# GpSimd's share of the weight splitting in an eight-core attention and mixture-of-experts kernel, moved to VectorE from the third group on

## The chip, the cores and the metric

The kernel runs on all 8 NeuronCores of one Trainium2 chip, each core on one batch element, with no exchange between them. The time is the device time of one execution in microseconds, that of the slowest core. Times in the rows are microseconds from the start of the profiled core's span.

## What is computed

For each of 8 batch elements (128 rows of 256 features), two layers, each of an attention over a small context and a feed-forward part with routed experts:

```python
x = x + xattn0(layernorm(x), ctx)     # 16 heads of 8
x = x + ffn0(layernorm(x))            # 16 experts of 176 units, top 4, and a shared one of 704
x = x + xattn1(layernorm(x), ctx)     # one head, softmax over the memory tokens
x = x + ffn1(layernorm(x))            # 32 experts of 96 units, top 8

# an expert part, for all experts e and rows n
g = einsum('nh,ehi->eni', h, w_gate)
u = einsum('nh,ehi->eni', h, w_up)
y = einsum('eni,eih->enh', silu(g) * u, w_down)
out = einsum('enh,ne->nh', y, comb)   # comb: the router's weights, 0 for experts not chosen
```

## The kernel before

**Experts as groups.** All experts of a layer are computed for all rows. Their units are laid side by side and cut into groups of 512 units: 7 groups in the first layer (0 to 6, the shared expert among them; group 0 has 448 units), 6 in the second (7 to 12). A group's weights are three blocks of 128 partitions x 1024: gate, up, down. Gate and up are multiplied in two parts each. The high part is a rounding to fp32r (`w_hi`), the low part the rest (`w_lo` = `raw` - `w_hi`), and the product is the sum of high x high, high x low and low x high (L962). The down block is used as it is (L983).

**Pieces.** The two blocks of a group that are split make four pieces of 128 x 512, p = 0 to 3 (0 and 1 gate, 2 and 3 up). `HIGH_BY(j, p)` names the engine that writes the high part of piece p of group j, `LOW_BY(j, p)` the one for the low part. The generator `split` (L309 to L323) goes through the pieces in order: for each of them an engine waits for the weights, copies the high part if that is its own (L319 on VectorE, L412 on ScalarE), and for the low part waits for the high part and subtracts (L322). Each engine has a `Splitter` whose `until(n)` makes its pieces up to n groups (n = 4.5 means the gate pieces of group 4). High parts are ScalarE's but for group 2, where they are VectorE's. Low parts are GpSimd's for groups 0 and 1; behind them pieces 0 to 2 are VectorE's and piece 3 is GpSimd's. `w_lo` lies in the memory of `raw`, so that a low part is written over its own source. Weights come through a ring of six groups; the queue waits for the products of the group six places ahead before it loads over them.

**The order is written by hand**, per engine, each in one queue:
- GpSimd: after the early constants, its low parts one after the other to the end (`low.until(GROUPS)`, L406), with nothing else in between.
- VectorE: 16 maxima of the first attention (L574), then `low.until(2.5)`, the first readout (L582, L583), `low.until(3)`, the second readout. Then the second layer norm and the router. In the expert part of a layer: `gated(first)`, `gated(first + 1)`, then for each further group `low.until(j + 4.5)`, `gated(j + 2)`, `low.until(j + 5)`. `gated` (L695) multiplies silu(gate), the router's weight and the up product. Behind the first layer's last gate come small preparations for the second (L701 to L706), `low.until(10)`, a wait for the last down projection, and the addition of the layer's result to x in two halves (L732). The second layer ends in the same way with L757.
- ScalarE: silu (L496), the copies of the transposed units (L502) and the high parts (L412) between them, up to four groups ahead.
- TensorE: products of group j + 2 (L962), transposes of the gated units of group j + 1 (L972), down projection of group j (L983). Before the products of a block it waits for high and low parts of that block, before L972 for `gated`. Behind the first layer it transposes x (L926), as soon as each half of L732 is done, for the second attention (L1029 and on). ScalarE copies these transposes at L525.

Of the kernel before, what the change touches and what calls it, by code (L numbers as in the profile page):

```python
# [23 lines left out]
P = 128  # L24
# [24 lines left out]
PIECES = SPLIT_BLOCKS * HALVES  # L49
# [30 lines left out]
EARLY_GROUPS = 2  # L80
# [3 lines left out]
BETWEEN = 3  # L84
POOL_AFTER_BLOCKS = (0.5, 1)
HIGH_BY = lambda j, p: "V" if j == EARLY_GROUPS else "A"
LOW_BY = lambda j, p: "P" if j < EARLY_GROUPS or p == PIECES - 1 else "V"


SHORT = FLAT0 - (G0 - 1) * UNITS  # L90
# [28 lines left out]
def count_until(by, who, j, p):  # L119

    return sum(by(a, b) == who for a in range(j + 1) for b in range(PIECES) if (a, b) <= (j, p))
# [19 lines left out]
def program(nc, a, out):  # L141
    with ExitStack() as ctx:
# [148 lines left out]
        def wait_split(eng, j, p, high=True, low=True):  # L291

            for by, done, asked in ((HIGH_BY, hi_done, high), (LOW_BY, lo_done, low)):
                for who in done:
# [4 lines left out]
        def piece(t, j, p, n=1):  # L299

            b, half = divmod(p, HALVES)
            src = {"raw": raw, "hi": w_hi, "lo": w_lo}[t]
            return src[:, j % RING, b, half * PIECE:(half + n) * PIECE]
# [5 lines left out]
        def split(eng, who, copy):  # L309


            for j in range(GROUPS):
                for p in range(PIECES):
                    high_by = HIGH_BY(j, p)
                    if who not in (high_by, LOW_BY(j, p)):
                        continue
                    wait_piece(eng, j, p)
                    if who == high_by:
                        copy(piece("hi", j, p), piece("raw", j, p)).then_inc(hi_done[who], 1)  # L319
                    if who == LOW_BY(j, p):  # L320
                        eng.wait_ge(hi_done[high_by], count_until(HIGH_BY, high_by, j, p))
# [4 lines left out]
        class Splitter:  # L326
# [5 lines left out]
            def until(self, groups):  # L332

                end = min(round(groups * PIECES), GROUPS * PIECES)
                for n in range(self.at, end):
                    j, p = divmod(n, PIECES)
                    if self.who in (HIGH_BY(j, p), LOW_BY(j, p)):
                        next(self.steps)
# [817 lines left out]
```

## Time and profile before

| | |
|---|---|
| median of 3 runs | 114.59 us (114.35 to 114.60) |
| the profiled execution, in all | 114.73 us |
| its span on the slowest core | 112.2 us |
| spans of the other cores | 111.3 to 112.0 us |
| TensorE busy | 105.9 us, 95% |
| VectorE busy | 74.5 us, 67% |
| ScalarE busy | 65.4 us, 58% |
| GpSimd busy | 44.0 us, 39% |

The span runs from the first to the last instruction of a core; the time in all contains some 2.5 us around it. A group of instructions is named by its source line, its engine and its operation. A time in brackets behind a timeline row is the idle time of that engine just before it, with the instruction that ended it. Rows that merge several instructions of a kind (x5) give the time from the first one's start to the last one's end; instructions of an engine can overlap a little.

### The profile page before, as it was taken

The numbers are of one execution on the slowest core, as the hardware profiler recorded it, in microseconds if no ns is written. First come the engines' busy times: TensorE is split into PE (matmuls) and PEld (weight loads), VectorE is DVE, ScalarE is ACT, GpSimd is POOL, SyncE is SP. The second block draws the span as 40 slices with busy tenths as digits, with TensorE's granted clock in tenths as the row PEclk, the third lists the DMA queues.
The fourth block names the chain that finished last, engine by engine and source line by source line (L and its number), as shares of the span: only waits on it lengthen the run. The fifth ranks groups of instructions, "written<-read, shape, count | busy, mean of one in ns | idle before, by whom it ended". The sixth has DMA issues, their size and how long they took to land.

```text
span 112.0 us, 1788 instructions; the slowest of 8 cores (111.3 to 112.2 us)
## 1 busy us (share of the span) xinstructions
PE 105.9 (95%) x561; PEld 78.0 (70%) x561; DVE 74.5 (67%) x198; ACT 65.4 (58%) x130; POOL 44.0 (39%) x55
## 2 busy tenths in 40 slices
PE   5989999999999999999999999987999999999990
PEld 2434477556755886868888888835888888788870
DVE  0566999475894469999956749763579998241301
ACT  4156817397972059998494954963189996222400
POOL 7982079895444000595230404040000999000000
PEclk9999999999999999999999999999999999999999
DMA  2799998999999357008999999999970000000001
GB/s 66 160 266 281 302 318 276 351 293 259 290 326 329 154 126 236 16 7 258 203 299 310 291 309 345 321 296 326 304 285 19 0 0 0 0 0 0 0 0 47
DMA packets 6784, 21.47 MB, mean 192 GB/s; under 512 B 884, under 2 KB 1784, under 8 KB 6776
## 3 DMA queue, kind: packets, MB, share of 16 engines
q1 hardware_dynamic: 6632, 21.23, 62.7%
q10 hardware_dynamic: 144, 0.13, 0.3%
q8 instruction: 4, 0.07, 0.3%
q14 instruction: 4, 0.03, 0.1%
HBM read 21.23 MB, written 0.13 MB: 191 GB/s over the span
## 4 chain that ended last, share of the span: by engine, by line
PE 93%; ACT 2%; DVE 1%; issue 1%; ACTq 0%
PE ps L962 33%; PE ps L983 20%; PE ps L764 10%; PE ps L972 5%; PE ps L815 5%; PE ps L846 4%; PE ps L804 4%; PE ps L781 2%; PE ps L829 2%; PE ps L1008 1%; PE ps L826 1%; PE ps L779 1%; ACT q_st L436 1%; PE ps L1029 1%; PE ps L866 1%
## 5 line engine op out<-in xcount | busy, mean ns | idle before, releaser
L322 POOL TENSOR_TENSOR w_lo<-raw,w_hi 128x512 fp32r<-128x512 f32 x19 | 31.9, 1694 | 44.3 <-ACT w_hi L412 41.5
L412 ACT ACTIVATE w_hi<-raw 128x512 fp32r<-128x512 f32 x48 | 27.4, 625 | 0.0
L322 DVE TENSOR_TENSOR w_lo<-raw,w_hi 128x512 fp32r<-128x512 f32 x33 | 25.9, 832 | 0.7 <-ACT w_hi L412 0.6
L983 PE MATMUL ps<-w_down,unitT 128*128 128x256 f32 (+1 forms) x104 | 24.5, 380 | 0.0
L962 PE MATMUL ps<-w_hi,hT_hi 128*128 128x512 f32 (+2 forms) x52 | 22.4, 431 | 0.2 <-ACT hT_hi L481 0.2
L695 DVE SCALAR_TENSOR_TENSOR arena<-arena,rout,ps 128x96 f32<-128x96 f32 (+10 forms) x59 | 15.2, 324 | 11.1 <-ACT arena L496 10.5
L983 PEld LDWEIGHTS ps<-w_down,unitT 128*128 128x128 f32 (+1 forms) x104 | 18.8, 190 | 2.4 <-issue 0.3
L962 PE MATMUL ps<-w_lo,hT_hi 128*128 128x512 f32 (+2 forms) x52 | 20.5, 393 | 0.0
L962 PE MATMUL ps<-w_hi,hT_lo 128*128 128x512 f32 (+2 forms) x52 | 16.2, 392 | 0.0
L764 PE MATMUL ps<-zeros 128*128 128x512 bf16 x39 | 13.2, 440 | 1.5 <-DVE zeros L599 1.2
L496 ACT ACTIVATE arena<-ps,rstd 128x512 f32<-128x512 f32 (+1 forms) x13 | 8.7, 684 | 10.0 <-PE ps L962 10.0
L574 DVE TENSOR_REDUCE neg_max<-ps 128x2 f32<-128x512 f32 x16 | 10.8, 689 | 4.8 <-PE ps L804 4.8
L962 PEld LDWEIGHTS ps<-w_hi,hT_hi 128*128 128x128 f32 x52 | 9.8, 188 | 3.1 <-issue 1.0
L446 ACT ACTIVATE arena<-ps 128x512 f32<-128x512 f32 x16 | 9.1, 595 | 3.9 <-PE ps L815 3.8
L502 ACT ACTIVATE unitT<-ps 128x512 f32<-128x512 f32 x13 | 7.8, 598 | 6.1 <-PE ps L972 5.6
L962 PEld LDWEIGHTS ps<-w_hi,hT_lo 128*128 128x128 f32 x52 | 9.8, 188 | 2.2
L962 PEld LDWEIGHTS ps<-w_lo,hT_hi 128*128 128x128 f32 x52 | 9.8, 188 | 1.8
L804 PE MATMUL ps<-k_bd,q_st 128*128 128x512 f32 x16 | 7.9, 492 | 0.1
L972 PE MATMUL ps<-late,arena 128*128 128x128 f32 (+1 forms) x52 | 7.8, 272 | 0.0
L764 PEld LDWEIGHTS ps<-zeros 128*128 128x128 bf16 x39 | 3.5, 110 | 6.0 <-issue 3.8
L972 PEld LDWEIGHTS ps<-late,arena 128*128 128x128 f32 (+1 forms) x52 | 6.4, 140 | 1.7 <-DVE arena L695 0.2
L815 PE MATMUL ps<-q_st,k_bd 128*128 128x256 f32 x32 | 6.8, 303 | 0.3 <-ACT q_st L436 0.2
(147 smaller groups left out, 104.1 us busy)
## 6 DMA issues: line engine op xcount, KB each, us to landing
raw<-in_weights SPq DMA_DIRECT2D x26, 512.0 KB, 8.7
w_down<-in_weights SPq DMA_DIRECT2D x13, 512.0 KB, 10.0
late<-in_late SPq DMA_DIRECT2D x1, 224.0 KB, 3.6
proj<-in_proj ACTq DMA_DIRECT2D x1, 131.0 KB, 3.0
x<-in_x SPq DMA_DIRECT2D x1, 128.0 KB, 2.8
mem<-in_mem SPq DMA_DIRECT2D x1, 128.0 KB, 3.0
out_x<-x SPq DMA_DIRECT2D x1, 128.0 KB, 2.0
gather<-in_gather SPq DMA_DIRECT2D x1, 72.0 KB, 11.2
```

What stands on the lines that cost most here:

```text
L322: eng.tensor_tensor(piece("lo", j, p), piece("raw", j, p), piece("hi", j, p).bitcast(F32), ALU.subtract).then_inc(lo_done[who], 1)
L412: high = Splitter(act, "A", lambda o, i: act.activation(o, i, ACT.Copy))
L446: act.activation(prob[:, i % PROBS, :], ps_exp(i)[:, :], ACT.Exp, scale=float(HD) ** -0.5).then_inc(A["exp"], 1)
L496: act.activation(gate[:, j % 2, 0:n], ps[j % 2][:, 0:n], ACT.Silu, scale=rstd[:, layer:layer + 1]).then_inc(F["silu"], 1)
L574: dve.tensor_reduce(neg_max[:, c % 2, t, :].rearrange("p (g n) -> p g n", g=PER)[:, pair * PAIR:(pair + 1) * PAIR, ROW_MAX], ps[4 + i % 2] ...
L695: ins = dve.scalar_tensor_tensor(unit[:, j % 2, at:end], gate[:, j % 2, at:end], comb[:, e:e + 1], ps[4 + j % 2][:, at:end], ALU.mult, ALU ...
L764: pe.matmul(ps[bank][:, :], zeros[:, 0:P], zeros[:, :], start=True, stop=True)
L804: pe.matmul(ps[4 + i % 2][:, :], q_st[:, c, t * P:(t + 1) * P], k_bd[:, c, pair * PAIR:(pair + 1) * PAIR, :], start=True, stop=True).then_ ...
L815: m = pe.matmul(ps_exp(i)[:, g * D:(g + 1) * D], k_bd[:, c, pair * PAIR + g, s * P:(s + 1) * P], q2_st[:, c % 2, :], start=True, stop=True)
L962: m = pe.matmul(o, rows_part[:, k, :], weights_part[:, slot, b, k * UNITS:k * UNITS + n], start=(i == 0), stop=(i == len(steps) - 1))
L972: m = pe.transpose(ps[6 + j % 2][0:n, c * P:(c + 1) * P], unit[:, j % 2, c * P:c * P + n], ident)
L983: m = pe.matmul(ps_acc, unitT[0:n, j % 2, u], w_down[0:n, j % DOWN_RING, w], start=(j == first and c == 0), stop=(j == last and c == chunk ...
```

## The change

One line of the table that assigns the pieces. GpSimd keeps the low parts of groups 0 and 1, all four pieces of them; from group 2 on all low parts are VectorE's. GpSimd has no instruction left behind its early ones.

```diff
 POOL_AFTER_BLOCKS = (0.5, 1)
 HIGH_BY = lambda j, p: "V" if j == EARLY_GROUPS else "A"
-LOW_BY = lambda j, p: "P" if j < EARLY_GROUPS or p == PIECES - 1 else "V"
+LOW_BY = lambda j, p: "P" if j < EARLY_GROUPS else "V"
```

What moves: 11 subtractions (L322), one of each group from 2 to 12, from GpSimd's queue into VectorE's, at the places where its `low.until` passes them. The order of TensorE, ScalarE and the DMA queue is as before.

GpSimd's queue, its tail from the second set of blocks of the first attention on, before:

```order
25 L397 MEMSET k_bd 128x1024
26 L401 COPY k_bd<-k_st 32x256 x4
27 L322 TENSOR_TENSOR w_lo<-raw,w_hi 128x512 x17
28 L142 UNCONDITIONAL_BRANCH
```

and after:

```order
25 L397 MEMSET k_bd 128x1024
26 L401 COPY k_bd<-k_st 32x256 x4
27 L322 TENSOR_TENSOR w_lo<-raw,w_hi 128x512 x6
28 L142 UNCONDITIONAL_BRANCH
```

Of its last 17 subtractions 6 are left; two more stand ahead of these rows in both.

VectorE's queue between the first layer's last gate (L695, 128x512) and the statistics of the updated x (L544), before:

```order
81 L695 SCALAR_TENSOR_TENSOR arena<-arena,rout,ps 128x512
82 L322 TENSOR_TENSOR w_lo<-raw,w_hi 128x512
83 L701 CAST r_hi<-late 128x64
84 L702 TENSOR_TENSOR r_lo<-late,r_hi 128x64
85 L704 CAST mask_f<-mask_u 128x128
86 L705 TENSOR_SCALAR mask<-mask_f 1x128
87 L706 TENSOR_REDUCE valid<-mask_f 128x1
88 L322 TENSOR_TENSOR w_lo<-raw,w_hi 128x512 x3
89 L732 TENSOR_TENSOR x<-x,ps 128x128 x2
90 L544 BN_STATS stats<-x 128x6
```

and after:

```order
82 L695 SCALAR_TENSOR_TENSOR arena<-arena,rout,ps 128x512
83 L322 TENSOR_TENSOR w_lo<-raw,w_hi 128x512 x2
84 L701 CAST r_hi<-late 128x64
85 L702 TENSOR_TENSOR r_lo<-late,r_hi 128x64
86 L704 CAST mask_f<-mask_u 128x128
87 L705 TENSOR_SCALAR mask<-mask_f 1x128
88 L706 TENSOR_REDUCE valid<-mask_f 128x1
89 L322 TENSOR_TENSOR w_lo<-raw,w_hi 128x512 x4
90 L732 TENSOR_TENSOR x<-x,ps 128x128 x2
91 L544 BN_STATS stats<-x 128x6
```

One subtraction more stands behind the gate, and one more right ahead of L732. Earlier in the same queue one stands newly between the copy L319 and the second readout's L582, and each run of 5 or 3 subtractions between two gates becomes one of 6 or 4.

## Rows read from the trace of the kernel before

**Rows 1.** Cores: span from first to last instruction, mean granted TensorE clock.

```profile
core 4: 112.2 us, clock 1.000
```

**Rows 2.** The page, part 1: busy us, share of the span, instructions.

```profile
PE 105.9 (95%) x561; PEld 78.0 (70%) x561; DVE 74.5 (67%) x198; ACT 65.4 (58%) x130; POOL 44.0 (39%) x55
```

**Rows 3.** Waits of TensorE: us in total, times, longest us.

```profile
PE ps L1033 <- ACT att L528: 0.7, 1, 0.7
...
PE ps L926 <- DVE x L732: 0.2, 1, 0.2
```

**Rows 4.** Chain that ended last, at the first layer's end: start, us, what.

```profile
69.84 3.47 PE ps L983 x16
...
73.34 0.30 DVE x L732
```

**Rows 5.** Subtraction L322: ns min/median/max by engine; then VectorE's group (busy, mean ns).

```profile
L322 DVE TENSOR_TENSOR w_lo<-raw,w_hi x33: 677/683/1779, 30.0 to 94.7; 128x512 fp32r<-128x512 f32 x33
...
L322 DVE TENSOR_TENSOR w_lo<-raw,w_hi 128x512 fp32r<-128x512 f32 x33 | 25.9, 832 | 0.7 <-ACT w_hi L412 0.6
```

**Rows 6.** Timeline of VectorE, first layer: start us, us, instructions, [idle before].

```profile
45.80 3.09 DVE L322 TENSOR_TENSOR w_lo<-raw,w_hi 128x512 fp32r<-128x512 f32 x5
48.81 1.11 DVE L695 SCALAR_TENSOR_TENSOR arena<-arena,rout,ps 128x96 f32<-128x96 f32 x4
49.85 3.04 DVE L322 TENSOR_TENSOR w_lo<-raw,w_hi 128x512 fp32r<-128x512 f32 x3
```

**Rows 7.** Timeline of VectorE, second layer.

```profile
86.86 3.09 DVE L322 TENSOR_TENSOR w_lo<-raw,w_hi 128x512 fp32r<-128x512 f32 x5
...
91.15 1.89 DVE L322 TENSOR_TENSOR w_lo<-raw,w_hi 128x512 fp32r<-128x512 f32 x3
93.42 1.37 DVE L695 SCALAR_TENSOR_TENSOR arena<-arena,rout,ps 128x96 f32<-128x96 f32 x6 [0.39 <-issue]
...
98.37 1.37 DVE L695 SCALAR_TENSOR_TENSOR arena<-arena,rout,ps 128x64 f32<-128x64 f32 x6 [2.42 <-ACT arena L496]
```

**Rows 8.** Timeline of VectorE around the first layer's end.

```profile
67.33 0.75 DVE L695 SCALAR_TENSOR_TENSOR arena<-arena,rout,ps 128x512 f32<-128x512 f32 x1 [1.51 <-ACT arena L496]
68.00 1.57 DVE L322 TENSOR_TENSOR w_lo<-raw,w_hi 128x512 fp32r<-128x512 f32 x1
...
71.12 1.89 DVE L322 TENSOR_TENSOR w_lo<-raw,w_hi 128x512 fp32r<-128x512 f32 x3 [0.62 <-ACT w_hi L412]
73.34 0.48 DVE L732 TENSOR_TENSOR x<-x,ps 128x128 f32<-128x128 f32 x2 [0.32 <-PE ps L983]
```

**Rows 9.** Timelines of ScalarE and GpSimd around the first layer's end.

```profile
70.37 2.18 ACT L412 ACTIVATE w_hi<-raw 128x512 fp32r<-128x512 f32 x4
...
74.04 0.47 ACT L525 ACTIVATE hT<-ps 128x128 f32<-128x128 f32 x2 [0.19 <-PE ps L926]
...
67.75 1.27 POOL L322 TENSOR_TENSOR w_lo<-raw,w_hi 128x512 fp32r<-128x512 f32 x1 [3.67 <-ACT w_hi L412]
72.69 1.45 POOL L322 TENSOR_TENSOR w_lo<-raw,w_hi 128x512 fp32r<-128x512 f32 x1 [3.68 <-ACT w_hi L412]
```

**Rows 10.** Timeline of VectorE around the readouts of the first attention.

```profile
31.02 1.65 DVE L322 TENSOR_TENSOR w_lo<-raw,w_hi 128x512 fp32r<-128x512 f32 x1
...
35.91 0.26 DVE L582 RECIPROCAL by_sum<-ps 128x16 f32<-128x16 f32 x1 [1.37 <-PE ps L858]
...
38.02 0.48 DVE L651 TENSOR_TENSOR hT_lo<-ps,hT_hi 128x128 fp32r<-128x128 f32 x2
```

**Rows 11.** Timeline of TensorE: transposes of the units of groups 2 and 10.

```profile
52.22 0.60 PE L972 MATMUL ps<-late,arena 128*128 128x128 f32 x4
...
98.12 0.60 PE L972 MATMUL ps<-late,arena 128*128 128x128 f32 x4
```

**Rows 12.** Stretches: busy us of PE, PEld, DVE, ACT, POOL, then clock, DMA share, GB/s.

```profile
68.00:74.00 6.00, 5.84 (x30) 4.69 (x28) 4.96 (x13) 4.26 (x7) 2.32 (x2) 1.00 1.01 324
74.00:84.00 10.00, 8.96 (x47) 6.77 (x47) 5.71 (x27) 4.58 (x14) 0.14 (x1) 1.00 0.94 308
```

## The prediction, made before the changed kernel was run

> **What bounds the kernel now.** I read the cores first, since the metric is the slowest of eight: the slowest has 112.2 us at a granted clock of 1.000 [rows 1], and the quickest is less than 1% ahead of it, so no core is a case of its own. Then the engines' shares: TensorE is busy 95% of the span, VectorE 67%, GpSimd 39% [rows 2]. TensorE is the bound, and the change gives it nothing to do or to leave out. So the only question is where TensorE, or the chain that feeds it, waits for VectorE, and how much idle time VectorE has just ahead of each such place. The list of TensorE's waits is short: five in all, one of them at the very start for VectorE's zeros; behind the start VectorE is in it once, with 0.2 us for an addition, at L926 [rows 3]. In the chain that ended last, the stretch at the end of the first expert layer reads: last down projections until 73.31, then VectorE's addition L732 from 73.34 for 0.30 us [rows 4], and behind it L926. There TensorE ends a layer, VectorE adds its result to x, and everything behind hangs on that. It is the one place in the experts where a late VectorE moves the end directly.
>
> **The change part by part.** Of each of the eleven groups 2 to 12, the fourth piece's subtraction (L322) goes from GpSimd to VectorE. GpSimd loses 11 of 19, VectorE goes from 33 to 44. TensorE, ScalarE and the DMA queue keep their order.
>
> The price of one on VectorE: the median of the 33 is 0.683 us, the largest 1.779 us [rows 5]. Back to back they overlap: five of them take 3.09 us at 45.80, so the start-to-start step is (3.09 - 0.68) / 4 = 0.60 us [rows 6], and at 86.86 it is the same [rows 7]. What stands behind a run of them starts before the last has ended: L695 at 48.81, the five ended at 48.89 [rows 6]. So an added piece costs what follows it 0.60 us. Eleven are 6.6 us of VectorE time.
>
> What is given back: where both engines work on L322 at once, VectorE's takes longer. At 68.00 one took 1.57 us beside GpSimd's of 67.75 [rows 8, 9]; three from 49.85 took 3.04 us [rows 6] where 2 x 0.60 + 0.68 = 1.88 would do. Over all 33 the mean is 0.832 us [rows 5], so the extra is 33 x (0.832 - 0.683) = 4.9 us. Of that 1.0 us lies at 31.02, in one piece of 1.65 us [rows 10], beside an early piece that stays on GpSimd. With GpSimd idle the other 3.9 us are given back. The Trainium skill, page SBUF — State Buffer, "Who interferes with whom", says that a VectorE instruction with two SBUF inputs and a GpSimd instruction that reads SBUF exclude each other; by that rule the trace agrees, with 1.57 us for a piece that else takes 0.683 us. What is given back pays part of the 6.6 us; whether either reaches the path is a matter of places.
>
> Now place by place.
>
> Between the two readouts of the attention: VectorE gets one more piece behind the L319 of 34.13, and L582 had idled 1.37 us before 35.91 [rows 10]. 0.60 us goes into 1.37 us. Cost: nothing, with 0.77 us to spare; if that cover were gone, the piece would delay the whole expert part by 0.60 us.
>
> First layer, behind the first two gates: six pieces for five, so L695 of group 2 starts at about 49.41 for 48.81 and ends near 50.45 (a L695 run of 1.11 us lets the next start 1.04 us behind its own start); its units are transposed by TensorE (L972) only at 52.22 [rows 6, 11], a spare of 1.8 us. Then four pieces at 0.60 from 50.45 give 52.85, where three had ended at 49.85 + 3.04 = 52.89: the contention given back pays for the piece. The next three gates had 1.51 us of idle time each, until ScalarE's silu, of which the last stands at 67.33 [rows 8]; one 0.60 goes into it. No cost.
>
> The end of the first layer. Behind the last gate there are two pieces for one, uncontended: 68.00 + 2 x 0.60 = 69.20, and the one had ended at 69.57, so the small preparations come earlier [rows 8]. They are followed by group 9's pieces, and these wait for ScalarE, whose four L412 run from 70.37 to 72.55 [rows 9]; VectorE starts at 71.12 after 0.62 us of idle time [rows 8]. That start can't come earlier, so what was saved ahead of it is lost. From 71.12 there were three pieces, 1.89 us, the last ended at 73.01, and 0.32 us of idle time followed until the down projection was through [rows 8]. Now there are four. The fourth's data is there in time: GpSimd, which waited for the same L412, started on it at 72.69 [rows 9], and VectorE comes to it at 71.12 + 3 x 0.60 = 72.93. L732 can start at 71.12 + 4 x 0.60 = 73.53 in place of 73.34. **Cost: 0.2 us on the path**, the 0.60 less what idle time covers of it. This is what the sum rests on: some 0.4 us of the piece are hidden, 0.2 us are not.
>
> What lies behind: L732, then L926, ScalarE's copies and the statistics all hang on L732, and none of them had a spare of 0.2 us: ScalarE's copy L525 had itself waited 0.19 us for L926 [rows 9], and 0.2 us more ahead of it is 0.2 us more. So the 0.2 us passes through to the end. GpSimd's piece at 72.69, which ran beside L732, is gone; the pair of L732 took 0.48 us [rows 8], just as a pair of the same kind did without GpSimd at 38.02 [rows 10]. No gain there. TensorE stands still 0.2 us more once; a longer stop, 0.7 us at L1033, stands in the same stretch [rows 3], and the granted clock was 1.00 (the 2.4 GHz level) from 74 to 84 us [rows 12].
>
> Second layer: six pieces for five from 86.86, so the three of 91.15 become four from 91.75, and L695 of group 10 starts at about 94.2 for 93.42 and ends at 95.5 [rows 7]. Its transposes start at 98.12 [rows 11]: a spare of 2.6 us. The last pieces are through by 96.8, two for one of 0.60 each, and VectorE had 2.42 us of idle time before 98.37 [rows 7]. No cost. TensorE asks for those last low parts only when it comes to the last group, past 98.12.
>
> The sum: 0 + 0 + 0.2 + 0 = 0.2 us. The profiled execution took 114.73 us in all (span 112.2), the median of the runs is 114.59 us. 114.59 + 0.2 = **114.8 us**. About 0.3%, which is 0.34 us, is what a measurement of this kernel can tell from no change, so this is a forecast of a small loss that falls within "same".
>
> **Bounds of the unknown.** The wait that is added has no row. From below: nothing is lost if the fourth piece fits; that needs a step of (73.34 - 71.12) / 4 = 0.55 us, and no row shows less than 0.60. From above: each piece keeps the next out for its full 0.683 us; then L732 comes at 71.12 + 4 x 0.683 = 73.85, a loss of 0.51 us. I take 0.60, since twelve steps in four runs of pieces have it (45.80, 71.12, 86.86, 91.15) and L695 at 48.81 started ahead of the end.
>
> **The rivals.**
> A. Slower beyond 0.3%: at the same place each piece, and L732 behind them, doesn't start until the piece ahead of it has fully ended. This decides from a step of (73.68 - 71.12) / 4 = 0.64 us on. With 0.683 us: 114.59 + 0.51 = 115.1 us. For it: the last piece's own 0.68 us is longer than the step. Against it: [rows 6]. The Trainium skill, VectorE: DVE Perf Modes, "The DRAIN you can't avoid", says that the next operation does not start until the pipeline is empty, and gives (N + 151) / 0.96 ns for an fp32 tensor_tensor; as an estimate by that page, 0.69 us for each piece and 115.1 us. The trace doesn't agree with that rule: its step is 0.60 us. Chance 0.12.
> B. Much slower: the contention had another cause than GpSimd (the weight DMAs run through it too), so that the fourth piece at 72.93 costs up to the 1.779 us of [rows 5]. L732 comes at 74.71: 114.59 + 1.37 = 116.0 us. Against it: the long ones stand where GpSimd was at work on L322, and the three from 71.12, with the DMA engines busy all of that time [rows 12], took 0.60 each. Chance 0.04.
> C. Faster: VectorE is in truth the bound by its contention, and freeing it moves the end. The price is at most the 3.9 us given back: 110.7 us. Against it: behind every one of these pieces VectorE waited for ScalarE or TensorE, and TensorE for nobody. Chance 0.03.
> D. Nothing at all: the small preparations and L412 move ahead, and with them the fourth piece. It would take ScalarE to start L412 before 70.37 [rows 9], but in its queue L412 follows the unit copy L502, which follows TensorE, and TensorE gets nothing earlier. 114.6 us, chance 0.06, within "same".
>
> **How the numbers follow.** The forecast has 0.75, with 114.7 to 114.9. Faster by over 0.3%: 0.03 (C). Slower by over 0.3%: A and B, 0.16. Same: forecast and D, 0.81. The range leaves out B and C; below it takes in D and the lowest of the runs shown, 114.35 against the median, above it A: 114.4 to 115.15 us.
>
> **What the profile of the changed kernel would show.** L322 on VectorE 44 times with a mean near 0.69 us rather than 0.83, and a largest of about 1.65 us left only ahead of 34 us, where GpSimd still has early pieces. At the end of the first layer four L322 in about 2.5 us, no idle time before L732, and its start 0.2 us behind the end of TensorE's L983; TensorE's wait at L926 grown from 0.2 us [rows 3] to about 0.4 us. All other waits of TensorE as before. The forecast is wrong if that wait grows by more than 0.34 us (A, B), if TensorE waits for VectorE at an L972 inside the layers, or if an L962 waits for a low part.

## The result, and the profile after

| | before | after |
|---|---|---|
| median of 5 runs each, taken together | 114.59 us (114.11 to 114.62) | 115.15 us (114.91 to 115.22) |
| after / before | | 1.0049, 95% interval 1.0026 to 1.0071 |
| the profiled execution, in all | 114.73 us | 115.18 us |
| its span on the slowest core | 112.2 us | 112.3 us |

The changed kernel is slower by 0.56 us, where 0.2 us was forecast. First the path, where the forecast can be compared row by row. The cores, then the engines' busy time (these answer to [rows 1, 2]):

```profile
core 0: 112.3 us, clock 1.000
...
core 7: 111.6 us, clock 1.000
```

```profile
PE 106.4 (95%) x561; PEld 78.2 (70%) x561; DVE 77.0 (69%) x209; ACT 65.5 (58%) x130; POOL 22.1 (20%) x44
```

GpSimd's busy time is halved, VectorE's grew by only 2.5 us for eleven more instructions. VectorE's own L322, ns min/median/max, then its group on the page (busy, mean ns), as in [rows 5]:

```profile
L322 DVE TENSOR_TENSOR w_lo<-raw,w_hi x44: 684/690/1647, 30.0 to 96.3; 128x512 fp32r<-128x512 f32 x44
```

```profile
L322 DVE TENSOR_TENSOR w_lo<-raw,w_hi 128x512 fp32r<-128x512 f32 x44 | 28.7, 710 | 1.0 <-ACT w_hi L412 0.9
```

33 took 25.9 us [rows 5], 44 take 28.7 us: the mean fell from 832 to 710 ns, and the median hardly moved. TensorE's waits, as in [rows 3]:

```profile
PE ps L1033 <- ACT att L528: 0.7, 1, 0.7
PE ps L926 <- DVE x L732: 0.4, 1, 0.4
```

Behind the start VectorE still stands in it once, and that wait went from 0.2 to 0.4 us. VectorE's timeline on the slowest core, from the readouts of the first attention to the last addition (start, us, instructions, idle before), as in [rows 8, 10]:

```profile
31.03 1.65 DVE L322 TENSOR_TENSOR w_lo<-raw,w_hi 128x512 fp32r<-128x512 f32 x1
...
34.60 0.69 DVE L322 TENSOR_TENSOR w_lo<-raw,w_hi 128x512 fp32r<-128x512 f32 x1
35.93 0.26 DVE L582 RECIPROCAL by_sum<-ps 128x16 f32<-128x16 f32 x1 [0.63 <-PE ps L858]
...
67.34 0.75 DVE L695 SCALAR_TENSOR_TENSOR arena<-arena,rout,ps 128x512 f32<-128x512 f32 x1 [1.55 <-ACT arena L496]
68.00 1.29 DVE L322 TENSOR_TENSOR w_lo<-raw,w_hi 128x512 fp32r<-128x512 f32 x2
...
71.13 2.50 DVE L322 TENSOR_TENSOR w_lo<-raw,w_hi 128x512 fp32r<-128x512 f32 x4 [0.90 <-ACT w_hi L412]
73.55 0.48 DVE L732 TENSOR_TENSOR x<-x,ps 128x128 f32<-128x128 f32 x2
...
98.59 1.37 DVE L695 SCALAR_TENSOR_TENSOR arena<-arena,rout,ps 128x64 f32<-128x64 f32 x6 [1.65 <-ACT arena L496]
...
109.55 0.42 DVE L757 TENSOR_TENSOR x<-x,ps 128x256 f32<-128x256 f32 x1 [4.63 <-PE ps L983]
```

The added piece at 34.60 is paid by L582's idle time. At 71.13 four pieces take 2.50 us, no idle time is left ahead of L732, and it starts at 73.55 where 73.34 was [rows 8]. In the chain that ended last the piece has become a link, which it was not in [rows 4]:

```profile
72.94 0.69 DVE w_lo L322
...
73.89 0.52 PE ps L926 x2
```

L757 starts at 109.55. In the kernel before it started at 109.33 on its slowest core, so 0.22 us lie between the two at the last addition, and nothing was added between L732 and it. That is what the forecast said of the path, to 0.02 us. But the runs are 0.56 us apart. Some 0.35 us are not on the path up to the last addition.

One thing near the end is new. The DMA queues of the stretch from 109 to 114 us (packets, MB, share of 16 engines), in which the output is stored, on core 4 of the kernel before:

```profile
q1 hardware_dynamic: 144, 0.13, 7.7%
```

and on core 5 of the kernel after:

```profile
q1 hardware_dynamic: 144, 0.13, 7.6%
q14 instruction: 1, 0.01, 0.6%
```

A packet of instructions is fetched behind the output. The count of that queue on the page of the profile, over the whole span, is 4 packets before, and after:

```profile
q14 instruction: 3, 0.02, 0.1%
```

The late packet is there on all 8 cores of the changed kernel and on none of the kernel before. The profile does not say whose queue q14 serves. A second queue of instructions, q8, has late packets too, but in both kernels; in the same stretch on core 0 of the kernel before:

```profile
q8 instruction: 1, 0.02, 1.4%
```

On three cores of the kernel before, q8's packet starts 1.7 to 2.1 us behind the core's last instruction. What is new is q14's late packet, and this was the lead for the experiments.

### The profile page after: what moved, and what is told of

Its sections match the earlier page's. It is cut to its first block, busy times and chain, and to the rows that moved or that the text cites. A ratio compares the mean times of both kernels' runs of the same rounds, so it can differ in the third digit from the quotient of the medians.

```text
span 112.1 us, 1787 instructions; the slowest of 8 cores (111.6 to 112.3 us)
## 1 busy us (share of the span) xinstructions
PE 106.4 (95%) x561; PEld 78.2 (70%) x561; DVE 77.0 (69%) x209; ACT 65.5 (58%) x130; POOL 22.1 (20%) x44
## 4 chain that ended last, share of the span: by engine, by line
PE 91%; DVE 3%; ACT 2%; issue 2%; DVEq 0%
PE ps L962 33%; PE ps L983 17%; PE ps L764 10%; PE ps L972 5%; PE ps L815 5%; PE ps L846 4%; PE ps L804 4%; PE ps L781 2%; PE ps L829 2%; DVE w_lo L322 2%; PE ps L1008 1%; PE ps L868 1%; PE ps L826 1%; PE ps L866 1%; PE ps L779 1%
## 5 line engine op out<-in xcount | busy, mean ns | idle before, releaser
L322 DVE TENSOR_TENSOR w_lo<-raw,w_hi 128x512 fp32r<-128x512 f32 x44 | 28.7, 710 | 1.0 <-ACT w_hi L412 0.9
L412 ACT ACTIVATE w_hi<-raw 128x512 fp32r<-128x512 f32 x48 | 27.4, 625 | 0.0
L695 DVE SCALAR_TENSOR_TENSOR arena<-arena,rout,ps 128x96 f32<-128x96 f32 (+10 forms) x59 | 15.2, 327 | 9.4 <-ACT arena L496 9.2
L322 POOL TENSOR_TENSOR w_lo<-raw,w_hi 128x512 fp32r<-128x512 f32 x8 | 10.1, 1284 | 2.9 <-ACT w_hi L412 2.6
```

What stands on the lines that cost most here:

```text
L322: eng.tensor_tensor(piece("lo", j, p), piece("raw", j, p), piece("hi", j, p).bitcast(F32), ALU.subtract).then_inc(lo_done[who], 1)
L412: high = Splitter(act, "A", lambda o, i: act.activation(o, i, ACT.Copy))
L695: ins = dve.scalar_tensor_tensor(unit[:, j % 2, at:end], gate[:, j % 2, at:end], comb[:, e:e + 1], ps[4 + j % 2][:, at:end], ALU.mult, ALU ...
```

## The experiments

Each kernel was timed in five rounds beside the kernel before, on the same chip. Two numbers say more than the total, since the cores differ at the start by up to 0.8 us: they are taken inside one core, between two instructions of VectorE, and hardly differ among the eight cores (medians of the eight, from the timelines). In the kernel before, L582 to the first layer's last L695 is 31.41 us, that L695 to L732 is 6.00 us, and L732 to L757 is 35.99 us. "Queue" is the number of instructions in GpSimd's queue, waits among them: 86 in the kernel before, 64 in the one after. "Late fetch" says whether q14 has its packet behind the last addition.

| kernel | queue | late fetch | L695 to L732 | L732 to L757 | ratio to before, 95% interval |
|---|---|---|---|---|---|
| null | 86 | no | 6.00 | 35.99 | 0.9998 (0.9978 to 1.0018) |
| null2 | 86 | no | 6.00 | 35.99 | 1.0006 (0.9987 to 1.0026) |
| short_queue | 69 | no | 6.00 | 35.98 | 0.9997 (0.9978 to 1.0015) |
| both_clean | 86 | no | 6.00 | 35.99 | 0.9992 (0.9967 to 1.0017) |
| only9 | 84 | no | 6.21 | 35.98 | 1.0022 (1.0000 to 1.0043) |
| back9 | 66 | yes | 6.00 | 35.98 | 1.0020 (0.9999 to 1.0042) |
| defer9 | 64 | yes | 6.00 | 35.99 | 1.0033 (1.0009 to 1.0058) |
| short66 | 66 | yes | 6.00 | 35.98 | 1.0031 (1.0006 to 1.0056) |
| again | 64 | yes | 6.21 | 35.98 | 1.0052 (1.0036 to 1.0069) |
| again2 | 64 | yes | 6.21 | 35.99 | 1.0046 (1.0021 to 1.0072) |
| late_pool | 86 | no | 6.20 | 36.04 | 1.0018 (0.9995 to 1.0041) |
| early_pad | 86 | no | 6.21 | 36.04 | 1.0028 (1.0008 to 1.0048) |
| pad3 | 70 | no | 6.21 | 36.04 | 1.0033 (1.0017 to 1.0049) |
| pad7 | 78 | no | 6.21 | 36.04 | 1.0026 (1.0006 to 1.0045) |
| defer9_pad | 86 | no | 6.00 | 36.05 | 1.0020 (0.9998 to 1.0042) |
| both2 | 86 | no | 6.00 | 36.05 | 1.0022 (1.0001 to 1.0043) |
| both_late | 86 | no | 6.00 | 36.05 | 1.0024 (0.9999 to 1.0049) |
| long_v | 86 | no | 6.00 | 36.05 | 1.0014 (0.9994 to 1.0034) |

**Is it real?** null and null2 are the kernel before, again and again2 the changed one, with an empty line more at the end and no other edit.

> The kernel before with one empty line more, as a program of its own. Open is where the rest of the loss is: the profiled execution after shows L732 0.2 us later and nothing else late, yet the median rose by 0.56 us. Theory 1 (0.2 us on the path, the rest scatter of the start, where TensorE's clock rises sooner or later, and of what lies around the span): ratio 1.000 within 0.002, 114.3 to 114.9 us, and span against time differing by 2.5 to 3.0 us from run to run. Theory 2 (what lies around the span depends on GpSimd being idle): ratio 1.000, and time less span near 2.5 us in every run.

> The kernel before once more as a program of its own: 1.000, and as the second such run it tells how far from 1 a ratio can lie by chance. Beyond 0.001 would mean that a third term of 0.002 isn't sure.

> The changed kernel once more, beside the other three on one chip. Theory 1: ratio 1.002, 114.8 us, if the first measurement's 0.56 us held 0.3 us of scatter. Theory 2: ratio 1.005 again, with time less span near 2.9 us in every run.

> The changed kernel once more, beside the three below. So far it was 1.0049 and 1.0052, where the piece of group 9 alone gave 1.0022 and all pieces but that one 1.0020. Of the 0.6 us, 0.2 us lie inside the span (slowest core 112.31 on the mean against 112.10), and 0.3 to 0.4 us outside it (time less span 3.0 us against 2.63). Theory G (GpSimd's empty queue behind 36 us costs 0.3 to 0.4 us outside the span) and theory V (VectorE's longer queue costs it): ratio 1.005 again. Theory S (scatter from program to program and from load to load): ratio anywhere from 1.002 to 1.005, time less span not the same as in the two measurements before.

The nulls read 0.9998 and 1.0006, the changed kernel 1.0049, 1.0052 and 1.0046 in three measurements. The 0.56 us are real, and a single ratio here is good to some 0.002.

**The path alone, and all but the path.** only9 moves the one piece that stands ahead of L732 and leaves the ten others on GpSimd:

```diff
-LOW_BY = lambda j, p: "P" if j < EARLY_GROUPS or p == PIECES - 1 else "V"
+LOW_BY = lambda j, p: "P" if j < EARLY_GROUPS or (j != G0 + 2 and p == PIECES - 1) else "V"
```

> The kernel before with the low part of the fourth piece of group 9 alone moved to VectorE; ten late instructions stay on GpSimd. Theory 1: the whole path loss, L732 0.2 us later, ratio the same as for the whole change within 0.001. Theory 2: 0.2 us alone, ratio 1.002, clearly less than the whole change.

back9 is the changed kernel with that one piece given back:

```diff
-LOW_BY = lambda j, p: "P" if j < EARLY_GROUPS else "V"
+LOW_BY = lambda j, p: "P" if j < EARLY_GROUPS or (j == G0 + 2 and p == PIECES - 1) else "V"
```

> The changed kernel with the low part of the fourth piece of group 9 alone given back to GpSimd, so that three pieces and not four stand ahead of L732, and GpSimd has one late instruction again. Theory 1: all of the path's loss is gone, ratio 1.000, and L732 has 0.3 us of idle time ahead of it. Theory 2 (idle GpSimd costs 0.3 us around the span, or the ten other pieces cost): ratio 1.002 to 1.003 stays.

The timeline of VectorE of only9, core 0, at the end of the first layer:

```profile
71.11 2.50 DVE L322 TENSOR_TENSOR w_lo<-raw,w_hi 128x512 fp32r<-128x512 f32 x4 [0.62 <-ACT w_hi L412]
73.52 0.48 DVE L732 TENSOR_TENSOR x<-x,ps 128x128 f32<-128x128 f32 x2
```

One moved piece does the whole of what the path lost: 6.00 becomes 6.21 us, and 1.0022 (1.0000 to 1.0043) is 0.25 us. That is the forecast's term by itself. back9 has 6.00 us again, and is still 1.0020 (0.9999 to 1.0042). So about as much more comes with the ten pieces that stand at places where the trace shows no wait. back9 has the late fetch, only9 has not.

**Away with the piece, GpSimd left short.** defer9 makes the fourth piece of group 9 on VectorE behind L746, where it idles:

```diff
-                low.until(last + 1 + BETWEEN)
+                low.until(last + 1 + BETWEEN - (0 if layer else 0.25))
...
             link(dve.reciprocal(weight[:, 1:2], weight[:, 0:1]))
-
+            low.until(G0 + BETWEEN)
```

> The changed kernel, with VectorE's fourth piece of group 9 taken from ahead of L732 and put behind L746, into 1.31 us of idle time. On the path it costs nothing there: L732 at 73.34 with 0.3 us of idle time ahead of it, the slowest core's span 0.2 us shorter than the changed kernel's. Theories G and V: what lies outside the span stays, ratio 1.003. Theory S, or if only the path counts: 1.000.

VectorE's timeline of defer9, core 0:

```profile
70.99 1.90 DVE L322 TENSOR_TENSOR w_lo<-raw,w_hi 128x512 fp32r<-128x512 f32 x3 [0.89 <-ACT w_hi L412]
73.20 0.48 DVE L732 TENSOR_TENSOR x<-x,ps 128x128 f32<-128x128 f32 x2 [0.32 <-PE ps L983]
...
76.75 0.69 DVE L322 TENSOR_TENSOR w_lo<-raw,w_hi 128x512 fp32r<-128x512 f32 x1
77.88 0.29 DVE L646 CAST hT_hi<-ps 128x128 fp32r<-128x128 f32 x1 [0.43 <-PE ps L1041]
```

The idle time of 0.32 us ahead of L732 is back as it was in [rows 8], and the piece at 76.75 is hidden. Yet the kernel stays at 1.0033. With all 44 pieces on VectorE and none on the path, some 0.3 us are still lost, and the late fetch is there.

**GpSimd's queue filled up again.** late_pool gives GpSimd eleven tiny memsets, 128 x 2, in place of its eleven subtractions, with their old waits. early_pad gives it the same with waits that are long fulfilled, so that its queue is through at about 38 us. In pad3 and pad7 it gets 3 or 7 of the early ones. The edit of early_pad (late_pool's differs in the waits, pad3's and pad7's in the number):

```diff
-        zeros = sb("zeros", [P, UNITS], BF16)
+        zeros, pad = sb("zeros", [P, UNITS], BF16), sb("pad", [P, 2 * GROUPS])
...
             low.until(GROUPS)
-
+            for j in range(EARLY_GROUPS, GROUPS): wait_piece(pool, 0, 3); pool.wait_ge(hi_done["A"], count_until(HIGH_BY, "A", 1, 3)); pool.memset(pad[:, 2 * j:2 * j + 2], 0.0)
```

> The changed kernel, with eleven small memsets (128x2) on GpSimd, each with the waits of the subtraction that it had at that place before, so that its queue is as long and ends as late as before, but asks nothing of VectorE. Theory G: the part outside the span is gone, time less span 2.6 us, ratio 1.002. Theory V: no change, ratio 1.005. Theory S: anything between.

> The changed kernel, with the same eleven memsets on GpSimd, but behind waits that are long satisfied, so that its queue is as long as before and yet ends near 38 us. Theory G, if what counts is late activity: ratio 1.005. Theory G, if what counts is the length of the queue: 1.002. Theory V: 1.005.

> The changed kernel with three small early memsets and their waits, 70 instructions on GpSimd. Theory Q, if the cost goes with an instruction fetch that comes at the very end: either as the changed kernel (1.005, and no fetch on that queue seen for it in the middle of the run) or as the filled queue (1.002, a further fetch near 35 us), nothing between. A cost that grows with the number of missing instructions: 1.004.

> The changed kernel with seven small early memsets and their waits, 78 instructions on GpSimd. Theory Q with a fetch: 1.005 or 1.002, the value going with whether that queue shows a third fetch between 30 and 50 us. A cost that grows with the number of missing instructions: 1.003.

All four read 1.0018 to 1.0033, mean 1.0026, where the changed kernel has 1.0049. Work that computes nothing and ends before the experts begin takes 0.25 us off the time, so what GpSimd is doing while the experts run is not the matter. Nor do the ratios show a proportion to what is filled in: 3 memsets read 1.0033 and 11 read 1.0028, within the noise of one ratio. The packet behind the end is gone in all four. It comes ahead of 60 us instead: from the start to there q14 has 3 packets in pad3, on each of the eight cores, and 2 in the changed kernel. On core 4 of pad3:

```profile
q14 instruction: 3, 0.02, 0.2%
```

and of the changed kernel:

```profile
q14 instruction: 2, 0.02, 0.1%
```

**GpSimd's queue made short with its work left in place.** The opposite edit, on the kernel before. short_queue drops waits that other waits already imply, and keeps all 19 subtractions on GpSimd:

```diff
-                    wait_piece(eng, j, p)
+                    if who != "P": wait_piece(eng, j, p)
...
-                if low.made:
-                    pool.wait_ge(lo_done["P"], low.made)
```

> The kernel before, all pieces where they were, but with GpSimd's queue cut from 86 to 69 instructions: its subtractions no longer wait for the weights' load as such (the wait for the high part contains it), and one wait for its own low parts is dropped. VectorE's order is untouched, so theory P (only the path through VectorE counts): 1.000. Theory Q: 1.003 if 69 lies on the short side, as the neighbour with 70 will show, with L732 in place and the 0.3 us behind the last addition; 1.000 if 70 lies on the long side too.

short66 goes three instructions further down: two loops over `parity` become one instruction each, one chained wait goes, and a memset of `centre` is VectorE's, at the very start (the loops' lines are left out here):

```diff
-            link(pool.memset(half_rows[:, :, :], 0.0))
+            link.aside(pool.memset(half_rows[:, :, :], 0.0))
...
-            pool.memset(centre[:, 1, :], -1.0).then_inc(A["centre"], 1)
...
-            dve.memset(zeros[:, :], 0.0).then_inc(zeroed, 1)
+            dve.memset(zeros[:, :], 0.0).then_inc(zeroed, 1); dve.memset(centre[:, 1, :], -1.0).then_inc(A["centre"], 1)
```

> The kernel before with all pieces where they were and GpSimd's queue cut further, from 69 to 66 instructions: two pairs of small constant operations merged into one each, one wait dropped, and one memset (centre, 128x128) moved to VectorE's idle time at the very start. Theory Q (the short queue leads to an instruction fetch behind the end of the work): a fetch on that queue at 112 to 114 us on every core, L732 in its old place with 0.3 us of idle time ahead of it, ratio 1.0025, some 0.3 us. Theory P (only VectorE's path counts): 1.000, and the late fetch, if it comes, costs nothing.

69 instructions cost nothing, 0.9997. 66 cost 1.0031, with L732 in its old place. The timeline of VectorE of short66, core 4, its slowest, and the queues there from 109 to 114 us:

```profile
71.14 1.89 DVE L322 TENSOR_TENSOR w_lo<-raw,w_hi 128x512 fp32r<-128x512 f32 x3 [0.68 <-ACT w_hi L412]
73.34 0.48 DVE L732 TENSOR_TENSOR x<-x,ps 128x128 f32<-128x128 f32 x2 [0.32 <-PE ps L983]
```

```profile
q1 hardware_dynamic: 144, 0.13, 7.8%
q14 instruction: 1, 0.01, 0.6%
```

So the loss appears without one subtraction moved, and the late packet with it. Over all kernels: those with 64 or 66 instructions have the packet behind the end on every core of their profile, those with 69 and more on none.

The records of the two kernels with 66 instructions, back9 and short66, also show where the time goes. GpSimd's queue closes with two semaphore instructions, which the timeline leaves out, and the other engines' last instructions follow within 0.06 us of the second. The two start 0.40 us apart on all eight cores of both kernels, and 0.08 us apart on every core of the other eighteen. That is 0.32 us in GpSimd's own queue, and the whole core waits for it. A gap of this size is there in the kernels with early memsets too, where nobody waits for it: in GpSimd's row of waits near 31 us two of them start 0.41 to 0.44 us apart, once on every core of pad3, pad7, early_pad, defer9_pad, both2 and both_clean, and their neighbours 0.09 us. In back9 and short66 the late packet starts only 0.6 to 0.9 us behind the last instruction, so it comes after the gap.

**Both remedies, and a rest.** defer9_pad takes defer9's and early_pad's edits together. both2 is the same once more, both_late has the late memsets instead.

> Both remedies together: VectorE's fourth piece of group 9 behind L746 instead of ahead of L732, and GpSimd's queue filled up with eleven small early memsets and their waits to the 86 instructions of the kernel before (the changed kernel has 64). Theory Q (GpSimd's queue: programs with 64 or 66 instructions on it spend 0.3 to 0.4 us more behind the last addition; those with 84 or 86 don't; late or early activity doesn't matter): both terms are gone, ratio 1.000 within 0.002, slowest core's span 112.1 us, time less span as that of the kernel before. Theory G (late activity of GpSimd): 1.003, as the one with the piece deferred alone. Theory S (scatter from program to program): nothing definite.

> The changed kernel with the fourth piece of group 9 behind L746 and GpSimd's queue filled to 86 instructions, once more. Both terms are gone: ratio 1.000 within 0.002. If it gives 1.002 again, a third term of 0.2 us is left in the other ten pieces.

> The same with the eleven small memsets on GpSimd at the late places of its former subtractions. Ratio 1.000 within 0.002; a third term would show as 1.002 here too, and one that comes from the early memsets only in the other run.

They should have come out as the kernel before, and read 1.0020, 1.0022 and 1.0024: 0.25 us too much, in three kernels on two chips, and without a late fetch. long_v asked whether VectorE's longer queue is the reason. It is the kernel before with ten tiny memsets more on VectorE, ahead of L757:

```diff
+                for n in range(10 * layer): dve.wait_ge(LD["x"], 16); dve.wait_ge(hi_done["A"], 40); dve.memset(pad[:, 2 * n:2 * n + 2], 0.0)
                 dve.wait_ge(F["down"], last + 1)
```

> The kernel before with ten tiny memsets and their waits put on VectorE in its 4.6 us of idle time ahead of the last addition L757: 276 instructions on its queue as in the programs with both remedies, instead of 256, and nothing else changed. If the third term of 0.2 us comes with the length of VectorE's queue: 1.002. If not: 1.000, with L757 at its old place either way.

1.0014 (0.9994 to 1.0034) decides nothing by itself. The intervals inside a core do. In all eight kernels that have the tile `pad`, whoever writes it and wherever, L732 to L757 is 36.04 or 36.05 us and L582 to the last L695 is 31.44 or 31.45 us. In all kernels without it these are 35.97 to 35.99 and 31.40 or 31.41 us. The probe has a price of its own of 0.10 us, which is 0.0009 of the 1.0022. both_clean lays the tile behind all others in SBUF, with defer9's edit and the eleven early memsets as in both2:

```diff
-        zeros, pad = sb("zeros", [P, UNITS], BF16), sb("pad", [P, 2 * GROUPS])
+        zeros = sb("zeros", [P, UNITS], BF16)
...
-        r_hi, r_lo = sb("r_hi", [P, N_LATE - AT_R0], F32R), sb("r_lo", [P, N_LATE - AT_R0], F32R)
+        r_hi, r_lo = sb("r_hi", [P, N_LATE - AT_R0], F32R), sb("r_lo", [P, N_LATE - AT_R0], F32R); pad = sb("pad", [P, 2 * GROUPS])
```

> The changed kernel with both remedies of defer9_pad, and the small tile that the added memsets write now laid behind all other tiles in SBUF. In the ten programs without that tile the traces have 31.41 us from L582 to the first layer's last L695 and 35.98 us from L732 to L757, on every core; in the eight with it 31.45 and 36.04. In those eight it lies in the middle of SBUF, so that every tile behind it, TensorE's operands hT_hi and hT_lo among them, lies 104 bytes further on; the 0.10 us builds up little by little over TensorE's L962. Theory of the probe's own price (the shifted tiles): now 31.41 and 35.98 again, L695 to L732 6.00, and the whole 0.10 us nearer to the kernel before than the mean 1.0022 of the three programs with both remedies: about 1.0013, at most 114.9 us. Rival (the memsets themselves, or the tile's mere presence): 31.45 and 36.04 stay, ratio 1.0022. Rival (the two terms alone are all there is and the three were high by chance): 31.41 and 35.98, ratio 1.000.

VectorE's timeline of both_clean, core 0, its slowest:

```profile
35.97 0.26 DVE L582 RECIPROCAL by_sum<-ps 128x16 f32<-128x16 f32 x1 [0.63 <-PE ps L858]
...
67.37 0.75 DVE L695 SCALAR_TENSOR_TENSOR arena<-arena,rout,ps 128x512 f32<-128x512 f32 x1 [1.55 <-ACT arena L496]
...
73.38 0.49 DVE L732 TENSOR_TENSOR x<-x,ps 128x128 f32<-128x128 f32 x2 [0.31 <-PE ps L983]
...
109.36 0.42 DVE L757 TENSOR_TENSOR x<-x,ps 128x256 f32<-128x256 f32 x1 [4.63 <-PE ps L983]
```

And of both2, core 4, where the tile lies in the middle:

```profile
35.89 0.26 DVE L582 RECIPROCAL by_sum<-ps 128x16 f32<-128x16 f32 x1 [0.63 <-PE ps L858]
...
67.34 0.75 DVE L695 SCALAR_TENSOR_TENSOR arena<-arena,rout,ps 128x512 f32<-128x512 f32 x1 [1.56 <-ACT arena L496]
...
73.35 0.49 DVE L732 TENSOR_TENSOR x<-x,ps 128x128 f32<-128x128 f32 x2 [0.31 <-PE ps L983]
...
109.40 0.42 DVE L757 TENSOR_TENSOR x<-x,ps 128x256 f32<-128x256 f32 x1 [4.63 <-PE ps L983]
```

From L582 to L695 it is 31.40 against 31.45 us, from L732 to L757 35.98 against 36.05 us. The memsets and their number are the same in both; only the tile's place differs. both_clean takes 0.9992 (0.9967 to 1.0017). Every low part from group 2 on is VectorE's in it, and no loss is seen. About 1.0013 was expected, and the three kernels with the tile in the middle are 0.0030 above it, of which the 0.10 us explain 0.0009. The rest is within the noise of these four ratios or has a cause that is not shown. Nothing is gained either: no version here beats the kernel before beyond its interval.

## Why the prediction was wrong

**What held, by its steps.** The second readout: the piece at 34.60 is paid by idle time, of which 0.63 us are left of 1.37. The forecast had 0.77 left: ahead of idle time a piece takes its full 0.69 us and some 0.05 us of gap, and not the step of 0.60. The gates: the first layer lost nothing, 31.41 us from L582 to the last gate before and after. The end of the first layer, the term on which the sum rested: four L322 in 2.50 us, no idle time, L732 later by 0.21 us, L926's wait 0.4 us. The contention: a mean of 710 ns in place of 832, and the one long L322 left is the one of 1.65 us at 31.03, beside an early piece of GpSimd. The second layer: L732 to L757 took 35.99 us before and 35.97 us after. The path came out as foretold, most of it to some hundredths of a microsecond.

**The step that failed is the sum**: "0 + 0 + 0.2 + 0 = 0.2 us", added to the median of the runs. With it I assumed that an engine which loses work off the path costs nothing where no wait shows it, and that what lies around the span stays as it is. GpSimd's term had been booked as a gain of 3.9 us of VectorE time, and nothing else of GpSimd was looked at. What relieving GpSimd does to the end of the program was put at nothing, without a row. In its place the runs showed a second term of about 0.3 us: with 64 or 66 instructions in GpSimd's queue, and not with 69 or more, a packet of instructions is fetched behind the last addition, and one less ahead of 60 us.

| | late fetch: no | late fetch: yes |
|---|---|---|
| piece ahead of L732: no | 0.9998 (null, null2, short_queue, both_clean) | 1.0028 (back9, defer9, short66) |
| piece ahead of L732: yes | 1.0022 (only9) | 1.0049 (the result, again, again2) |

These are means of the ratios of the kernels named. Down the first column the piece costs 0.0024, down the second 0.0021; along the rows the fetch costs 0.0030 and 0.0027. The two terms add up: 0.25 and 0.3 us are the 0.56 us measured. Single ratios are good to 0.002 only, and one cell has a single one; what carries the sizes are the rows, 0.21 us on the path and the 0.32 us of GpSimd's gap.

What is shown of the second term and what is not: that GpSimd's queue length switches the late packet is shown, both ways (early_pad, pad3, pad7 and short66), without an exception in twenty kernels. That the time goes with it is shown by the groups above and not by every single ratio: back9 reads 1.0020 with the packet, defer9_pad, both2 and both_late read 1.0020 to 1.0024 without it. With 66 instructions the time is seen as the 0.32 us in GpSimd's queue at the close. With 64, the changed kernel among them, the two closing instructions are 0.08 us apart, and the packet comes later, some 4.1 us behind L757's start where it is about 3.6 us with 66. That the same gap stands there behind the last recorded instruction, where the time around the span grew, is argued and not seen. It does not look as if the execution merely waited for the packet to land: the gap of the kernels with 66 lies ahead of the packet, q14's packet ends at most 2.1 us behind the last instruction in the result and in again, and q8's late packet in the kernel before ends 2.8 to 3.0 us behind it without such a loss. Why GpSimd stops there is open.

**The rivals.** A gives 115.1 us, which is near the 115.15 us measured, and the upper end of the forecast's range was drawn to take A in; that the measured time stands right at this end is luck. A comes there by another way: it wanted L732 at 73.85, and it stands at 73.55, with four pieces in 2.50 us, which is a step of (2.50 - 0.69) / 3 = 0.60 us. L732 starts 0.08 us ahead of the end of the last piece. The prediction took from the Trainium skill, VectorE: DVE Perf Modes, "The DRAIN you can't avoid", that the next operation waits for an empty pipeline. The same section adds that a next operation that is not held starts earlier, and with this the trace agrees: 0.60 us from start to start for pieces of 0.69 us. A time that agrees with a rival is no evidence for its mechanism. B: the fourth piece took no longer than the others, and the mean of the 44 fell; the contention was GpSimd's. C: about 3.8 us were given back to VectorE (33 x 0.832 + 11 x 0.690 - 44 x 0.710), and none came off the time. D: L412 did not move, and the piece was not free.

## What to carry to other kernels

Where work goes to an engine with time to spare, add its step at each point where that engine adds up a layer's result, and take off the idle time just ahead: that gave 0.2 us here to 0.01 us. Then look at the engine that is relieved, too: how many instructions are left in its queue, when the last instruction fetch comes, and whether the engine's closing instructions, for which all others wait, come later than before. When 0.3% matter, repeat the null, read intervals inside one core rather than totals, and lay a probe's memory behind everything else, since a tile of 104 bytes in the middle of SBUF cost 0.10 us.

## What was not expected of the hardware

- The length of GpSimd's queue mattered though GpSimd has nothing to do at the end. 64 and 66 instructions cost about 0.3 us against 69, 70, 78, 84 and 86, which are alike. Where the packet's time appears differs. With 64 the packet comes about 1.5 us behind the last recorded instruction, and the time around the span grows (mean of the runs 2.8 to 3.0 us, kernel before 2.45 to 2.63, though both2, pad3 and defer9_pad have 2.70 to 2.75 without a late fetch). With 66 it comes about 0.65 us behind, and the span itself ends later: L757 to the end of the span is 2.93 us on the mean of the cores, in the kernel before and the nulls 2.6 to 2.75. There GpSimd's two closing instructions are 0.40 us apart instead of 0.08.
- Tiles shifted by 104 bytes in SBUF, TensorE's operands `hT_hi` and `hT_lo` among them, made the stretch from L582 to L695 0.04 us and the one from L732 to L757 0.06 us longer, on every core of eight kernels. It builds up over the stretch; which instruction pays for it the rows do not resolve.
- VectorE and GpSimd held each other up, both ways. VectorE's piece of 0.68 us took 1.57 us in [rows 8], and with GpSimd gone 44 pieces cost VectorE only 2.8 us more than 33 had. GpSimd's own L322 took 1694 ns on the mean of its 19 before and 1284 ns on that of the 8 left. The Trainium skill, SBUF — State Buffer, "Who interferes with whom", says that a VectorE instruction with two SBUF inputs contends with a GpSimd instruction that reads SBUF, and the trace agrees.
